# Linear attention with rotary positions: rotation partners by a row shuffle of the bent query and key

**Profiler page.** How to read it: one execution, slowest core, us unless ns; L and a number is a source line. 1 busy time by engine, 2 the same in 40 slices (tenths; PEclk the granted TensorE clock), 3 DMA queues, 4 the chain that set the end, 5 groups by cost and what they waited for, 6 DMA issues and landing times. The chain is left out here.

```text
span 864.2 us, 14788 instructions
## 1 busy us (share of the span) xinstructions
PE 769.7 (89%) x4886; PEld 499.5 (58%) x4886; DVE 592.9 (69%) x1362; ACT 434.4 (50%) x783; POOL 447.8 (52%) x459
## 2 busy tenths in 40 slices
PE   5889999996998978968899999999999999887786
PEld 3455555564897758934554555565555546333676
DVE  2588888675766746727667878877877776716673
ACT  1444444412435653312574757575766656553653
POOL 2545444312343843530393948576675858683353
PEclk9899999987999998975999999999999999999999
DMA  6300000002000000000000000000000000000012
GB/s 205 112 19 2 0 0 2 2 2 55 2 2 16 1 1 13 2 27 0 2 1 2 1 1 2 1 0 1 0 0 2 1 2 1 1 2 1 1 37 62
DMA packets 18662, 12.54 MB, mean 15 GB/s; under 512 B 4434, under 2 KB 17473, under 8 KB 18474
## 3 DMA queue, kind: packets, MB, share of 16 engines
q1 hardware_dynamic: 18218, 11.65, 4.5%
q0 software_dynamic: 384, 0.13, 0.1%
HBM read 9.53 MB, written 2.11 MB: 13 GB/s over the span
## 5 line engine op out<-in xcount | busy, mean ns | idle before, releaser
L1947 DVE TENSOR_REDUCE a_top<-a_ps_m 128x1 f32<-128x512 f32 x256 | 166.8, 665 | 63.5 <-PE a_ps_m L1724 63.0
L1865 ACT ACTIVATE a_expo<-a_ps_s 128x512 f32<-128x512 f32 x256 | 149.5, 604 | 77.4 <-PE a_ps_s L1734 71.5
L1674 POOL TENSOR_TENSOR a_expo_sum<-a_expo_sum,a_expo 128x512 f32<-128x512 f32 x112 | 146.9, 1312 | 18.5 <-ACT a_expo L1865 7.1
L1724 PE MATMUL a_ps_m<-a_key_hi,a_q_hi 128*128 128x512 f32 x256 | 111.6, 443 | 12.4 <-DVE a_top L1947 9.4
L1733 PE MATMUL a_ps_s<-a_q_both,a_key_hi 128*128 128x512 f32 x256 | 112.1, 438 | 1.6 <-ACT a_expo L1865 1.1
L1674 POOL TENSOR_TENSOR a_expo_sum<-a_expo 128x512 f32<-128x512 f32 x56 | 72.0, 1285 | 66.7 <-ACT a_expo L1865 66.6
L1734 PE MATMUL a_ps_s<-a_q_hi,a_key_lo 128*128 128x512 f32 x256 | 102.3, 400 | 0.0
L812 DVE TENSOR_TENSOR masked<-ps_e,causal 128x512 f32<-128x512 f32 x128 | 79.1, 680 | 13.2 <-PE ps_e L576 13.2
L1733 PEld LDWEIGHTS a_ps_s<-a_q_both,a_key_hi 128*128 128x128 f32 x256 | 48.7, 190 | 56.4 <-ACT a_expo L1865 41.9
L1916 DVE RECIPROCAL a_inverse<-a_total 128x64 f32<-128x64 f32 x128 | 66.3, 531 | 21.3 <-ACT a_total L1854 21.3
L1724 PEld LDWEIGHTS a_ps_m<-a_key_hi,a_q_hi 128*128 128x128 f32 x256 | 51.5, 201 | 44.2 <-DVE a_top L1947 24.9
(11 more groups left out here) (344 smaller groups left out, 1591.5 us busy)
## 6 DMA issues: line engine op xcount, KB each, us to landing
x<-in_L_attn_x_dram SPq DMA_DIRECT2D x8, 256.0 KB, 2.9
gates<-gate_scratch SPq DMA_DIRECT2D x1, 2048.0 KB, 7.3
out_dram<-x SPq DMA_DIRECT2D x8, 256.0 KB, 2.3
wmod<-in_L_wmod_dram SPq DMA_DIRECT2D x2, 384.0 KB, 4.1
f_wo<-in_L_attn_W_O_dram SPq DMA_DIRECT2D x1, 512.0 KB
z_w<-in_L_ffn_w_dram SPq DMA_DIRECT2D x2, 256.0 KB
cos<-in_cos_dram SPq DMA_DIRECT2D x1, 256.0 KB
sin<-in_sin_dram SPq DMA_DIRECT2D x1, 256.0 KB
```

Source lines behind the costliest of these rows:

```text
L1674: eng.tensor_tensor(expo_sum[:, h % RING, :], expo[:, h % RING, 0, :] if t == 1 else expo_sum[:, h % RING, :], expo[:, h % RING, t, :], AL ...
L1724: eng.matmul(ps_m[n % 2][:, :], q_hi[:, p, h, t * P:(t + 1) * P], key_hi[:, p, :], start=True, stop=True).then_inc(rough, 1)
L1865: eng.activation(expo[:, h % RING, t, :], ps_s[n % 2][:, :], ACT.Exp, scale=SCALE).then_inc(expo_done, 1)
L1947: eng.tensor_reduce(top[:, n:n + 1], ps_m[n % 2][:, :], AX.X, ALU.max).then_inc(top_done, 1)
```

**Old kernel.**

| quantity | value |
|---|---|
| measured, median of 3 | 864.08 us (861.01 to 867.0) |
| profiled execution, its own time | 866.1 us |
| its span on the core | 864.2 us |
| TensorE (PE) busy | 769.7 us, 89% |
| VectorE (DVE) busy | 592.9 us, 69% |
| ScalarE (ACT) busy | 434.4 us, 50% |
| GpSimd (POOL) busy | 447.8 us, 52% |
| window 90 to 120 us (linear attention), PE / DVE / ACT / POOL busy | 28.69 / 23.82 / 12.19 / 10.93 us |
| granted TensorE clock in that window | 1.00 of full speed |

**Computes.**

```python
def _rope(t):
    ...
    cos = jnp.concatenate([jnp.cos(ang), jnp.cos(ang)], axis=-1)
    sin = jnp.concatenate([jnp.sin(ang), jnp.sin(ang)], axis=-1)
    t1, t2 = (t[..., :d // 2], t[..., d // 2:])
    rot = jnp.concatenate([-t2, t1], axis=-1)
    return t * cos + rot * sin
q = jax.nn.silu(x @ Wq)
k = jax.nn.silu(x @ Wk)
v = x @ Wv
...
q = _rope(q)
k = _rope(k)
energy = jnp.einsum('bhnd,bhmd->bhnm', q, k)
energy = energy * mask                        # causal, no softmax
out = jnp.einsum('bhnm,bhmd->bhnd', energy, v)
out = out.transpose(0, 2, 1, 3).reshape(b, n, EMBED)
gate = jax.nn.sigmoid(x @ Wg1 @ Wg2)
out = out * gate
... layer norm of out with ln_w, ln_b
return out @ Wo
```

**Change tried.** The second projections of query and key, their weights and their SiLU evictions are taken out. VectorE copies the rows of the bent query and key, each to the row 4 away in its head, with a row shuffle within groups of 32 partitions (`swap_halves`). The cosine product goes to a tile of its own. On VectorE the two shuffles stand behind the second mask group, and the query's add moves from before the third mask group to behind it; on GpSimd the sine products move behind both cosine products. TensorE projects the key right behind the query, then the values, then the gate.

```diff
--- before.py
+++ after.py
@@ -419,11 +419,10 @@
         wq, wk, wv, wo, wg1, wg2, lnw, lnb = w.wq, w.wk, w.wv, w.wo, w.wg1, w.wg2, w.lnw, w.lnb
         cos, sin, causal, own_head, head_of_four = w.cos, w.sin, w.causal, w.own_head, w.head_of_four
         minus_half, v_heads, w_in, x_in, W_IN = w.minus_half, w.v_heads, w.w_in, w.x_in, w.W_IN
-        wq_rot, wk_rot = m.sb("wq_rot", [P, D]), m.sb("wk_rot", [P, D])
         wg1T, wg = m.sb("wg1T", [8, P]), m.sb("wg", [P, D])
 
         xn, hT = w.xn, m.sb("hT", [P, N])
-        act = {n: m.sb("act_" + n, [P, N]) for n in ("q", "q_rot", "k", "k_rot")}
+        act = {n: m.sb("act_" + n, [P, N]) for n in ("q", "q_rot", "q_cos", "k", "k_rot", "k_cos")}
         qr = [m.sb(f"qr{p}", [P, N]) for p in (0, 1)]
         kr = [m.sb(f"kr{p}", [P, N]) for p in (0, 1)]
         q_heads = m.sb("q_heads", [P, 2, J0, N])
@@ -445,6 +444,7 @@
         turned, hT_done, k_tok_done = S("turned"), S("hT_done"), S("k_tok_done")
         filled, emptied = [S("filled0"), S("filled1")], [S("emptied0"), S("emptied1")]
         cos_done, sin_done, rot_done, q_heads_done = S("cos_done"), S("sin_done"), S("rot_done"), S("q_heads_done")
+        swapped = S("swapped")
         v_heads_done = S("v_heads_done")
         energy_done, masked_done, av_done, gated_done = S("energy_done"), S("masked_done"), S("av_done"), S("gated_done")
         o_turned, stats2_done, moments2_done, ve2_done, rstd2_done, shift2_done = (
@@ -453,8 +453,8 @@
             S("on_done"), S("on_turned"), S("oT_done"), S("wo_g_done"), S("y_done"), S("x_done"))
 
 
-        USES = 4
-        Q, Q_ROT, K, K_ROT, V, GATE, KT, SUMS = range(2 * USES)
+        USES = 3
+        Q, K, V, GATE, KT, SUMS = range(2 * USES)
 
         fold = Fold(m, k, raw.w, raw, ps_p, emptied, B * USES)
 
@@ -475,11 +475,14 @@
             def _(eng):
                 eng.wait_ge(w_in, W_IN)
 
-                def turn_by_position(s, i):
+                def by_cosine(s, i):
                     name = "qk"[i]
-                    eng.wait_ge(emptied[0], nth(2 * i, s))
-                    eng.tensor_tensor(act[name][:, :], act[name][:, :], cos[:, :], ALU.mult).then_inc(cos_done, 1)
-                    eng.wait_ge(emptied[1], nth(2 * i + 1, s))
+                    eng.wait_ge(emptied[i], nth((Q, K)[i], s))
+                    eng.tensor_tensor(act[name + "_cos"][:, :], act[name][:, :], cos[:, :], ALU.mult).then_inc(cos_done, 1)
+
+                def by_sine(s, i):
+                    name = "qk"[i]
+                    eng.wait_ge(swapped, 2 * s + i + 1)
                     eng.tensor_tensor(act[name + "_rot"][:, :], act[name + "_rot"][:, :], sin[:, :], ALU.mult).then_inc(sin_done, 1)
 
                 def place_values(s, p):
@@ -505,11 +508,13 @@
                     if late is not None:
                         gate_output(late)
                     if front is not None:
-                        turn_by_position(front, 0)
+                        by_cosine(front, 0)
                     if late is not None:
                         late_rstd(late)
                     if front is not None:
-                        turn_by_position(front, 1)
+                        by_cosine(front, 1)
+                        by_sine(front, 0)
+                        by_sine(front, 1)
                     if ahead is not None:
                         w.norm_rstd(eng, k, ahead)
                     if front is not None:
@@ -519,8 +524,10 @@
                     gate_output(s)
                     late_rstd(s)
 
-                turn_by_position(0, 0)
-                turn_by_position(0, 1)
+                by_cosine(0, 0)
+                by_sine(0, 0)
+                by_cosine(0, 1)
+                by_sine(0, 1)
                 place_values(0, 0)
                 raw.pool_setup(eng)
                 w.norm_rstd(eng, k, 1)
@@ -545,7 +552,7 @@
                         for t in range(T):
                             last = eng.matmul(ps_p[0][:, t * P:(t + 1) * P], hT[:, t * P:(t + 1) * P], wv[:, :], start=True, stop=True)
                     else:
-                        last = eng.matmul(ps_p[n % 2][:, :], {Q: wq, Q_ROT: wq_rot, K: wk, K_ROT: wk_rot, GATE: wg}[n][:, :], hT[:, :],
+                        last = eng.matmul(ps_p[n % 2][:, :], {Q: wq, K: wk, GATE: wg}[n][:, :], hT[:, :],
                                           start=True, stop=True)
                     last.then_inc(filled[n % 2], 1)
 
@@ -628,21 +635,19 @@
                     carried(s, p)
                     if front is not None:
                         project(front, Q)
-                        project(front, Q_ROT)
+                        project(front, K)
                     if late is not None:
                         turn_gated(late, front)
                     energy(s, p, 1)
                     values(s, p, 0)
                     if front is not None:
-                        project(front, K)
-                        project(front, K_ROT)
+                        project(front, V)
                     else:
                         fold.tensor_turn_queries(eng)
                         fold.tensor_turn_keys(eng)
                     energy(s, p, 2)
                     values(s, p, 1)
                     if front is not None:
-                        project(front, V)
                         project(front, GATE)
                     else:
                         fold.tensor_turn_values(eng)
@@ -672,15 +677,12 @@
                 warm(eng, k, ps_o, 0, 1)
                 eng.wait_ge(w_in, W_IN)
                 project(0, Q)
-                eng.wait_ge(w_ready, 1)
-                project(0, Q_ROT)
                 eng.transpose(ps_e[0][0:8, 0:P], wg1[:, :], k.ident[:, :]).then_inc(wg_t, 1)
                 project(0, K)
-                project(0, K_ROT)
                 eng.wait_ge(wg_c, 1)
                 eng.matmul(ps_e[1][:, 0:D], wg1T[:, :], wg2[:, :], start=True, stop=True).then_inc(wg_m, 1)
                 project(0, V)
-                eng.wait_ge(w_ready, 2)
+                eng.wait_ge(w_ready, 1)
                 project(0, GATE)
                 turn_k(0, 0)
                 sums(0, 0)
@@ -697,7 +699,7 @@
                 def bend(s, n):
                     eng.wait_ge(filled[n % 2], nth(n, s))
                     eng.wait_ge(rot_done, 2 * s)
-                    eng.activation(act[("q", "q_rot", "k", "k_rot")[n]][:, :], ps_p[n % 2][:, :], ACT.Silu).then_inc(emptied[n % 2], 1)
+                    eng.activation(act["qk"[n]][:, :], ps_p[n % 2][:, :], ACT.Silu).then_inc(emptied[n % 2], 1)
 
                 def part_heads(s, p, before):
 
@@ -739,9 +741,7 @@
                     if front is not None:
                         modulate(front)
                         bend(front, Q)
-                        bend(front, Q_ROT)
                         bend(front, K)
-                        bend(front, K_ROT)
                     else:
                         fold.scalar_queries(eng)
                     if late is not None:
@@ -763,13 +763,10 @@
 
                 modulate(0)
                 bend(0, Q)
-                bend(0, Q_ROT)
                 eng.wait_ge(wg_t, 1)
                 eng.activation(wg1T[:, :], ps_e[0][0:8, 0:P], ACT.Copy).then_inc(wg_c, 1)
                 bend(0, K)
-                bend(0, K_ROT)
                 eng.wait_ge(wg_m, 1)
-                eng.wait_ge(w_ready, 1)
                 eng.activation(wg[:, :], ps_e[1][:, 0:D], ACT.Copy).then_inc(w_ready, 1)
                 keep_values(0, 0)
                 keep_gate(0, 0)
@@ -781,22 +778,23 @@
             def _(eng):
 
                 eng.wait_ge(w_in, W_IN)
-                for src, rot in ((wq, wq_rot), (wk, wk_rot)):
-                    for half in (0, 1):
-                        of = lambda t, h: t[:, :].rearrange("p (n h r) -> p n h r", h=2, r=4)[:, :, h, :]
-                        last = eng.tensor_copy(of(rot, half), of(src, 1 - half))
-                last.then_inc(w_ready, 1)
 
                 def normalise(s):
                     eng.wait_ge(turned, s)
                     w.normalise(eng, k, s)
+
+                def swap_halves(s, i):
+                    name = "qk"[i]
+                    eng.wait_ge(emptied[i], nth((Q, K)[i], s))
+                    apart(eng, k.passed)
+                    eng.stream_shuffle(act[name + "_rot"][:, :], act[name][:, :], [c ^ (HD0 // 2) for c in range(32)]).then_inc(swapped, 1)
 
                 def rotate(s, p, i):
                     name = "qk"[i]
                     eng.wait_ge(cos_done, 2 * s + i + 1)
                     eng.wait_ge(sin_done, 2 * s + i + 1)
                     rot = (qr, kr)[i][p]
-                    eng.tensor_tensor(rot[:, :], act[name][:, :], act[name + "_rot"][:, :], ALU.add).then_inc(rot_done, 1)
+                    eng.tensor_tensor(rot[:, :], act[name + "_cos"][:, :], act[name + "_rot"][:, :], ALU.add).then_inc(rot_done, 1)
 
                 def keep_sums(s, p):
```

(12 more changed lines are left out.)

**Effect.** Slower: a run takes 1.8% more time than it did.

The changed kernel takes 878.25 us (median of 4, 876.92 to 879.98), the kernel before 862.55 us over the same runs. The ratio is 1.0183, 95% interval 1.0125 to 1.0241: slower by about 16 us. The profiled execution took 876.9 us, its span 875.0 us, against 866.1 and 864.2 us before; that one profile of before is among its longer executions (they lie between 856 and 867 us), so the pair of traces shows 10.8 of the 16 us.

What follows compares the result with a forecast made beforehand. The prediction took the late chain through the query's add, heads, copy and output product to limit each full step. From 864.1 us, plus 6.5 for six steps, minus 1 for the prologue: 869.6, say 870 us, range 863 to 879.

Steps and rivals of the forecast that it cites:

- the path of the loss: In full linear-attention steps, the query's add, head-split queries, late copy and output product follow the third mask group, about 1.1 us later.
- TensorE's lower clock: In some full steps, new idle time could bring TensorE to its lower clock; a slow-side risk without a size.
- the freed projections of TensorE would become waits: In full steps, two projections of 1.02 us each per sample leave TensorE; most of what is freed becomes idle time.
- The step that failed in size: On VectorE, two shuffles of 0.68 us come, the query's 1.80 us add leaves; third mask group starts about 0.4 us earlier.
- the term of 1.1 us per step: Output product in each full step at 111.7 instead of 110.63 us, about 1.1 us later; six steps give +6.5 us.
- The prologue's gain of about 1 us: In the prologue, two projections, two evictions and the weight copies leave, giving back about 1 us.

**Why the forecast was right, and which terms were mis-sized.**

The forecast was 870 us, slower by some 6 us, with a range of 863 to 879 us; measured were 878.25 us against 862.55 us, a ratio of 1.018. The direction and the path of the loss were right. The number was not close: it lies just inside the range, and the forecast had given 0.66 to a time within 1% and 0.28 to the outcome that came, slower by over 1%. That the range held owes something to luck, as its sum had no term for TensorE's lower clock.

The main cause of the slowdown is the time of the two row shuffles on VectorE between the second and the third mask group, with the late sample's work hanging on it. In each full step the shuffles of 128x512 took VectorE 1.37 us there, and the late sample's shift (a 128x4 instruction) behind them waited 0.7 us for GpSimd. These 2.0 us used up what the removal of the query's add from that place had freed, so the third mask group started no earlier, while the add and all that follows it now stood behind the group. Cut to 64 columns, the shuffles and that wait shrank by 1.6 us together, and the ordinary step fell from 22.3 to 20.6 us, the length that it had before; the kernel took 863.95 us.

- That the freed projections of TensorE would become waits: right. TensorE was busy 94% of the full steps before and 83% after; it waits 0.72, 1.49 and 1.85 us in an ordinary step, for masks, masks and the late copy.
- That the loss runs through the query's add behind the third mask group, then the head-split queries (2.56 us), then the late sample's copy, then the output product: right. With the copy ahead of the heads the kernel took 865.26 us with the shuffles still in, and a step at full clock lost 0.9 us instead of 1.75; the rest of it is then a wait of 1.00 us for the fourth mask group. But the add's place costs only beside the shuffles: moved alone in the kernel before, it left the time at a ratio of 0.9997 (859.79 us), since the third mask group then starts 1.7 us earlier.
- The step that failed in size is the third mask group, forecast 0.4 us earlier and measured 0.25 us later. The shuffles were sized well (0.68 us estimated, rows of 0.73 us that start 0.64 us apart). The forecast counted the wait for GpSimd as gone together with the add, but the next VectorE instruction with two inputs in SBUF, a shift of 128x4, took it over: 0.83 us instead of 0.13 us. With 0.65 us more the term of 1.1 us per step becomes the 1.75 us measured in a step at full clock (22.30 against 20.55 us). The six steps were taken as alike; five lost that much, the sixth 0.37 us, 9.1 us in all where the forecast had 6.5.
- The lower clock of TensorE was named only as a risk on the slow side, with no price. It came in four of six steps and cost time in three: the granted clock fell to 0.52 behind waits of 1.49 and 1.85 us, the last values took 1.94 us instead of 1.08 and the state sums 1.62 us instead of 0.94, 1.55 us per step and 4.7 us in the profile. In the fourth the long rows came ahead of the wait for the copy and only shortened it. With two useless projections in those waits the clock stayed at 1.00, every step was back at 22.3 us or below, and the kernel took 869.78 us.
- The prologue's gain of about 1 us: not shown. The two traces have 1.0 us at the start of the six steps (51.50 against 52.54 us), but the kernel before with only the query's add moved, whose prologue is the old one, was there at 49.38 us. At the first `state` product of all the two traces stand at 30.01 and 30.52 us and that kernel at 29.75 us, so a gain of 1 us can't be told from the spread between executions.

In the two profiled executions the stage ends 9.7 us later: 13.8 us in the six steps, less 1.0 us ahead of them and 3.0 us behind. The 3.0 us behind go with the clock (a granted clock of 0.50 from 185 to 191 us in the profile before, 1.00 in this stretch after), so about 14 of the measured 16 us are accounted for by the six steps; this is an estimate from one trace of each. From the end of the stage on, where the code is the same, the traces of all eight kernels take 656.0 to 665.5 us, and such differences hide the rest.

**What to carry to other kernels.**

When work is taken from the busiest engine, ask which engine ends the step last in its place: here the freed TensorE time became waits, and the partner copies went to VectorE in the one stretch where a later engine's chain hung on it. A wait for another engine that ends with a removed instruction isn't saved until it is clear that the next one of the same kind won't take it over. Price the clock as well: an engine that now waits two or three times a step may run its next matmuls at half the rate; here that cost time only where no later wait took it up.

**What the runs showed of the hardware.**

- A row shuffle of 128x512 f32 on VectorE takes 0.73 us, of 128x64 0.22 us; the row that loads its pattern takes 0.01 us. GpSimd's products of 128x512 beside it kept their 1.26 to 1.28 us, and with GpSimd idle for most of its time (the shuffle behind the shift, where the shift was moved ahead) it took 0.72 us. The Trainium skill, page "VectorE: DVE Perf Modes", section "The perf-mode tier table (the rule you actually need)", gives the shuffle the single rate of an f32 add; here the add takes 0.68 us and agrees.
- Waits on TensorE can cost more than their length, and an earlier start can go with a longer time: with the shift moved ahead of the shuffles the step at full clock was 0.3 us shorter, but long steps came four times instead of three, the six steps took 137.5 against 136.8 us and the kernel 882.03 against 878.25 us. The Trainium skill, page "TensorE: Matmul & The Clock Gate", section "HAM oscillation — how this bites in real kernels", tells of waits for a DMA within a loop that bring the clock down again and again. The granted clocks of 0.52 with the waits and 1.00 with them filled agree with that, though the waits here are for VectorE and ScalarE, 1.85 us at most, and the clock fell in four steps of six.
- A VectorE instruction of 128x4 can take as long as the GpSimd instruction beside it: the shift took 0.83 us where it began during a sine product and ended with it (110.27 and 110.26 us), 0.52 us where it began late in a cosine product (107.30 and 107.27 us), and 0.13 us in the kernel before.
